# A gated block with experts: tile-by-tile rows, four weight buffers, another order in the up stage, and fourteen products ahead

## The chip, the cores and the metric

The kernel runs on one core of a Trainium2 chip. The metric is the device time of one execution in microseconds, as a median of several runs. A core has TensorE (products into the eight banks of PSUM), VectorE, ScalarE and GpSimd, and SyncE, which here issues most DMAs. Each engine works through its own list in order; between engines, semaphores tell when something is there.

## What is computed

`x` is 4 x 256 tokens of 512 values. `xn` is its layer norm. One branch is a projection with a mask: the smaller half of each row by magnitude is set to zero. The other is a mixture of 16 experts, two per token, and a shared expert. The result is `x + s * g`.

```python
xn = _layernorm(x)
# first branch (I = 1376)
s = silu(xn @ w_gate.T)
k = int(0.5 * I)
s[the k smallest |s| of each row] = 0
s = (s * (xn @ w_up.T)) @ w_down.T
# second branch
scores = softmax(xn @ router_w + router_b) + router_bias
# the best 2 of 4 groups, in them the best 2 of 16 experts
y = sum over the two experts of gate * ((silu(xn @ w1 + b1) * (xn @ w2 + b2)) @ w3 + b3)
z = (silu(xn @ sw1 + sb1) * (xn @ sw2 + sb2)) @ sw3 + sb3
g = silu(y + z)
out = x + s * g
```

Everything is float32. The large products are made from a rounded high part and the rest as a low part (`product3`: high by high, high by low, low by high); the experts' products are plain float32.

## The kernel before

The 1024 tokens are eight tiles of 128 (`NT`), in two halves of four (`HALF`). TensorE's list has these stages: the tiles are transposed to `xnT`; the gate products of all tiles come, one tile as three pieces of up to 512 columns (`NP_` = 3), with the router in the last piece; the shared expert (`shared_psum`); the up products of the tiles 0 to 7 (`project`, line 1148), which go to banks 0 to 2 and 3 to 5 by turns, so that tile t + 2 waits for VectorE's `multiply_up(t)` (line 990, semaphore `su_ready`); then the experts; then the down products of the tiles (`transpose_products`, `shared_third`, loop from line 1297).

The mask needs for each row the magnitude that half of its values lie under. It is searched by half of the tiles in five rounds (`search_start`, `count`, `narrow`): in a round each of the four tiles is compared with its current guess and counted, the first `BY_DVE` tiles on VectorE (line 874), the others on ScalarE (line 542); `narrow` then makes the next guess from all four counts. `largest_counted`, `exact_threshold` and `check_cut` find the exact limit. `check_cut` leaves the number of rows in which the search fell short in `bad`; GpSimd sums it over the partitions (`sum_bad`, line 464), and `general_search` (line 938) reads the sum into a register and branches over a long fallback. `apply_mask` then clears `s`, and ScalarE makes the magnitudes of the second half from the place that the first half leaves (`magnitude`, line 523). The first search lies beside the gate and shared products, the second beside the up products.

The experts work on 16 tiles of 128 gathered token rows (`FULL` = 16; further tiles only if the routing leaves partly filled ones, `n_extra`), in pairs. For tile j: GpSimd gathers its rows into one of four `xg_slots` (`gather_tokens`, line 454), TensorE transposes them, ScalarE copies `xgT`, TensorE makes h with w1 and w2 (`project_h`, line 1230), ScalarE takes silu, VectorE multiplies (`mul_h`, line 1047), TensorE makes y with w3 (`project_y`, line 1239), ScalarE copies it, SyncE stores it. TensorE's list of pair p is: transposes of both tiles, y of the pair before and h of this one by turns.

SyncE's list carries the weights (`serve_pair`, line 337): for tile j it waits for y of tile j - 2, loads w3 of tile j, waits for h of tile j, loads w12 of tile j + 2 into the same buffer unless the expert is the same (`load_w12`, line 313), waits for the copy of y of tile j - 2 and stores it. `w12` and `w3` have two buffers each. Between those steps it issues the four parts of the down weights (`load_down_part`). Their high parts are made by ScalarE in pairs 3 and 4, their low parts by GpSimd (seven chunks of 128 rows, line 472) and by VectorE (four, line 1078).

Space is shared by `overlay`: tensors of different stages lie at the same address. `xg_more` (slots 2 and 3) lies where `xnT_high` was, whose layout is by chunk of 128 input columns first and by token second; so gather 2 waits for all up products:

```python
elif j == 2:
    pool.wait_ge(S["up_psum"], NT * NP_)
```

The order of VectorE's list in the second search is, round by round, `count` of two tiles, `narrow`, `multiply_up(2 + n)`.

## Time and profile before

| | us |
|---|---|
| median of 3 runs | 323.52 (322.22 to 324.37) |
| the profiled execution, device time | 321.59 |
| its span, first to last instruction | 319.8 |
| TensorE busy | 294.0 (92%) |
| TensorE loading weights | 244.4 (76%) |
| VectorE busy | 209.4 (65%) |
| ScalarE busy | 131.5 (41%) |
| GpSimd busy | 81.4 (25%) |

The profile gives each instruction with its start from the span's beginning and its length; for TensorE the lengths of neighbours overlap, as products are pipelined, so the step from one start to the next tells its rate. It also gives, for idle time, what ended it, and for each stretch the clock that TensorE was granted (1.00 is full speed, 2.4 GHz; the lower level is half of it).

### The profile page before, as it was taken

How to read it: one execution, taken by the hardware profiler on the slowest of the kernel's cores; microseconds unless marked ns; L12 is line 12 of the kernel's file. 1: busy time of each engine (PE TensorE's matmuls, PEld its weight loads, DVE VectorE, ACT ScalarE, POOL GpSimd, SP SyncE). 2: the span in 40 equal slices, each digit the busy share in tenths (PEclk: the TensorE clock that was granted, in tenths of full speed). 3: DMA queues.
4: the chain of work that ended last, by engine and by line, in shares of the span. 5: the costliest groups of instructions: out<-in, count | busy, mean ns of one | idle time of the engine just before them, and what ended most of it. 6: DMA issues, size and time to landing. Idle time of an engine off the chain costs nothing.

```text
span 319.8 us, 4355 instructions
## 1 busy us (share of the span) xinstructions
PE 294.0 (92%) x1480; PEld 244.4 (76%) x1480; DVE 209.4 (65%) x446; ACT 131.5 (41%) x210; POOL 81.4 (25%) x82
## 2 busy tenths in 40 slices
PE   0799999999999999589998889899799999999995
PEld 0699888887888888478888677688588888887883
DVE  4964388999899979899998915412746435522531
ACT  2566553796692105544413419454352202220200
POOL 5529000278201100000006413227535222022000
PEclk9999999999999999969999979999989999999999
DMA  7929950000900620000003998964845543324200
GB/s 235 373 82 321 398 203 2 1 1 3 335 20 0 181 88 1 0 2 0 0 2 90 313 321 259 360 231 161 243 157 160 167 131 92 107 67 129 68 33 33
DMA packets 22055, 42.95 MB, mean 134 GB/s; under 512 B 3185, under 2 KB 5281, under 8 KB 22034
## 3 DMA queue, kind: packets, MB, share of 16 engines
q1 hardware_dynamic: 18898, 34.25, 31.1%
q0 software_dynamic: 3136, 8.43, 8.9%
q8 instruction: 11, 0.18, 0.2%
q14 instruction: 10, 0.08, 0.1%
HBM read 30.07 MB, written 12.61 MB: 133 GB/s over the span
## 4 chain that ended last, share of the span: by engine, by line
PE 68%; DVE 15%; DMA 8%; issue 3%; SPq 2%; ACT 2%; POOL 1%; DVEq 0%; ACTq 0%
PE bank L1135 18%; PE bank L1137 18%; PE bank L1136 18%; PE bank L1235 5%; DMA w<-expert_w 5%; PE bank L1244 3%; PE bank L1279 3%; DVE top L914 2%; DVE work L913 2%; DVE w_low L1002 2%; DVE work L874 2%; DVE s L977 2%; PE bank L1145 1%; DMA s<-x 1%; DMA xg_more<-xn_rows,slot_token 1%
## 5 line engine op out<-in xcount | busy, mean ns | idle before, releaser
L1135 PE MATMUL bank<-w_high,xnT_high 128*128 128x512 f32 (+2 forms) x192 | 73.1, 381 | 4.7 <-DVE s L996 4.6
L1136 PE MATMUL bank<-w_low,xnT_high 128*128 128x512 f32 (+2 forms) x192 | 72.8, 379 | 0.0
L1137 PE MATMUL bank<-w_high,xnT_low 128*128 128x512 f32 (+2 forms) x192 | 72.6, 378 | 0.0
L1135 PEld LDWEIGHTS bank<-w_high,xnT_high 128*128 128x128 f32 x192 | 37.0, 193 | 11.2 <-DVE s L996 4.9
L1136 PEld LDWEIGHTS bank<-w_low,xnT_high 128*128 128x128 f32 x192 | 37.0, 193 | 5.8
L1137 PEld LDWEIGHTS bank<-w_high,xnT_low 128*128 128x128 f32 x192 | 36.9, 192 | 5.7
L1235 PEld LDWEIGHTS bank<-xgT,w 128*128 128x128 f32 x256 | 32.1, 199 | 8.5 <-issue 7.0
L542 ACT ACTIVATE act_junk<-mag_rows,cur 128x1376 bf16<-128x1376 f32 x20 | 28.8, 1442 | 19.2 <-DVE cur L907 14.1
L1135 PE MATMUL bank<-w_high,sdT_high 128*128 128x512 f32 (+1 forms) x88 | 35.2, 400 | 0.0
L1137 PE MATMUL bank<-w_high,sdT_low 128*128 128x512 f32 (+1 forms) x88 | 34.8, 396 | 0.0
L1136 PE MATMUL bank<-w_low,sdT_high 128*128 128x512 f32 (+1 forms) x88 | 34.6, 393 | 0.0
L1235 PE MATMUL bank<-xgT,w 128*128 128x128 f32 x256 | 32.8, 284 | 0.8 <-DMA w<-expert_w 0.4
L874 DVE TENSOR_SCALAR_CACHE_REDUCE work<-mag_rows,cur 128x1376 bf16<-128x1376 f32 x20 | 32.9, 1644 | 0.5
L1113 DVE TENSOR_TENSOR y_sb<-mix_g,bank 128x512 f32<-128x512 f32 x8 | 5.5, 688 | 40.7 <-PE bank L1137 40.0
L459 POOL DMA_INDIRECT xg_more<-xn_rows,slot_token x8 | 9.5, 1193 | 66.0 <-PE bank L1137 50.9
L444 POOL DMA_INDIRECT slot_token_dram<-token_no,list_at x16 | 17.0, 1063 | 33.5 <-issue 33.5
L1051 DVE SCALAR_TENSOR_TENSOR hT<-bank,tile_b,sil 128x128 f32<-128x128 f32 x16 | 5.6, 350 | 28.4 <-ACT sil L644 27.6
L1244 PE MATMUL bank<-w,hT 128*128 128x512 f32 x32 | 17.5, 629 | 6.0 <-DMA w<-expert_w 6.0
L687 ACT ACTIVATE sdT_high<-bank 128x512 fp32r<-128x512 f32 (+1 forms) x24 | 11.7, 561 | 26.0 <-PE bank L1279 26.0
L1136 PEld LDWEIGHTS bank<-w_low,sdT_high 128*128 128x128 f32 (+1 forms) x88 | 16.7, 190 | 4.0
L1137 PEld LDWEIGHTS bank<-w_high,sdT_low 128*128 128x128 f32 (+1 forms) x88 | 16.5, 188 | 4.1
L1135 PEld LDWEIGHTS bank<-w_high,sdT_high 128*128 128x128 f32 (+1 forms) x88 | 16.7, 190 | 3.8
(204 smaller groups left out, 472.9 us busy)
## 6 DMA issues: line engine op xcount, KB each, us to landing
slot_y<-y_sb SPq DMA_DIRECT2D x1, 4096.0 KB, 17.9
w<-expert_w SPq DMA_DIRECT2D x16, 256.0 KB, 3.8
slot_y<-y_sb SPq DMA_DIRECT2D x16, 256.0 KB, 3.2
w<-expert_w SPq DMA_DIRECT2D x6, 512.0 KB, 5.0
s<-w_gate_t SPq DMA_DIRECT2D x2, 1024.0 KB, 10.8
xn_rows<-mag_rows SPq DMA_DIRECT2D x1, 2048.0 KB, 8.6
w_raw<-w_up_t SPq DMA_DIRECT2D x2, 1024.0 KB, 7.1
w_raw<-w_down_t SPq DMA_DIRECT2D x2, 1024.0 KB, 7.6
```

What stands on the lines that cost most here:

```text
L444: pool.indirect_dma_start(out=slot_token_dram, out_offset=bass.IndirectOffsetOnAxis(ap=list_at[k][:, t:t + 1], axis=0), in_=token_no[:, t: ...
L459: pool.indirect_dma_start(out=xg_slots[j % 4], out_offset=None, in_=xn_rows, in_offset=bass.IndirectOffsetOnAxis(ap=slot_token[:, j:j + 1] ...
L542: nc.scalar.activation(act_junk[:], mag[:, i, :], ACT.Sign, bias=cur[h][:, 0, i:i + 1], scale=-1.0, accum_out=signs[h][:, i:i + 1]).then_i ...
L687: nc.scalar.activation(sdT_high[:, t % 2, 4 * q * P:(4 * q + n) * P], bank[q][:, 0:n * P], ACT.Copy).then_inc(S["sdT_high_ready"], 1)
L874: step(V.tensor_scalar(junk, mag[:, i, :], cur[h][:, 0, i:i + 1], None, ALU.is_le, ALU.add, accum_out=counted[h][:, i:i + 1]))
L913: step(V.scalar_tensor_tensor(work[:], mag[:, i, :], low[h][:, 0, i:i + 1], mag[:, i, :], ALU.is_le, ALU.mult))
L1135: TE.matmul(dst, stat_high, mov_high, start=first, stop=False)
L1136: TE.matmul(dst, stat_high, mov_low, start=False, stop=False)
L1137: return TE.matmul(dst, stat_low, mov_high, start=False, stop=last)
L1235: ins = TE.matmul(bank[2 + b][:, m * P:(m + 1) * P], w12[:, b, (m * HC + k) * M:(m * HC + k + 1) * M], xgT[:, b, k * P:(k + 1) * P], start ...
L1244: TE.matmul(bank[4 + b][:], hT[:, b, :], w3[:, b, 0:H], start=True, stop=True).then_inc(S["y_psum"], 1)
L1279: ins = TE.transpose(bank[q][0:b - a, (k % 4) * P:(k % 4 + 1) * P], s[:, t, a:b], ident[:])
```

## The change

- `xnT_high` and `xnT_low` are laid out tile by tile. The shared products read four tiles of 128 columns as their moving operand, 2 KB apart.
- Gathers 2 and 3 wait for two up tiles and not for eight. `w12` gets two more buffers, which lie where the first four tiles of `xnT_low` were, and loads for tile j + 4. w3 is loaded only if the expert differs from that of tile j - 2.
- SyncE issues down parts 0 and 1 after the last up product and parts 2 and 3 after the first two h. Its pairs are written out one by one. The w12 loads past tile 15 only happen if there are further tiles.
- In the second search VectorE counts one tile and ScalarE three. `multiply_up(1)` comes ahead of `general_search(0)`, `multiply_up(2)` ahead of the second search, and `multiply_up(3 + n)` between count and narrowing of round n. No `largest_counted` stands between them any more; `mul_h` starts after the first of them.
- `bad` is summed by a product with ones on TensorE, after the first piece of up tile 2 and after pair 2.
- The high parts of the down weights are made chunk by chunk by ScalarE in pairs 3 to 7, all low parts by VectorE, and the first tile's down products wait for each chunk by itself.
- TensorE makes 14 products of `ones` and `ident`, which are read by nobody, ahead of its first transposes.

```diff
-    LISTED = SLOT_TILES + 2
+    LISTED = SLOT_TILES + 4
...
-    BY_DVE = (2, 2)
-    BY_POOL = IC - HALF
+    BY_DVE = (2, 1)
+    BAD_BANK = 6
+    WARM = 14
...
-            [("xnT_high", [P, HC, T], F32R)])
-        sdT_low, x_end, xnT_low = overlay([("sdT_low", [P, 2, IC * P], F32R), ("x_end", [P, 2, H], F32)],
-                                          [("xnT_low", [P, HC, T], F32R)])
+            [("xnT_high", [P, NT, HC, P], F32R)])
+        w12_more, sdT_low, x_end, xnT_low = overlay([("w12_more", [P, 2, W12], F32)],
+                                          [("sdT_low", [P, 2, IC * P], F32R), ("x_end", [P, 2, H], F32)],
+                                          [("xnT_low", [P, NT, HC, P], F32R)])
...
-            def load_w3(j, b):
-                e = expert_of(j)
-                sp.dma_start(w3[:, b, :], expert_w3[bass.ds(e * P, P), :]).then_inc(w3_loaded[b], 16)
-                return e
+            def load_w3(j, b, there=None):
+                e = expert_of(j)
+
+                def load():
+                    sp.dma_start(w3[:, b, :], expert_w3[bass.ds(e * P, P), :]).then_inc(w3_loaded[b], 16)
+
+                if there is None:
+                    load()
+                else:
+                    with sp.If(e == there):
+                        sp.sem_inc(w3_loaded[b], 16)
                     with sp.If(e != there):
                         load()
                 return e
...
-            def serve_pair(p):
+            def serve_pair(p, odd, coming=None):
                 for b in range(2):
                     j = p * 2 + b
+                    before_it = expert_of(j - 2)
                     sp.wait_ge(S["y_psum"], j - 1)
-                    there = load_w3(j, b)
-                    sp.wait_ge(S["h_psum"], j + 1)
-                    load_w12(j + 2, b, there)
+                    there = load_w3(j, b, before_it)
+                    if coming is None:
+                        sp.wait_ge(S["h_psum"], j + 1)
+                        load_w12(j + 4, odd * 2 + b, there)
+                    else:
+                        with sp.If(coming):
+                            sp.wait_ge(S["h_psum"], j + 1)
+                            load_w12(j + 4, odd * 2 + b, there)
                     sp.wait_ge(S["y_ready"], j - 1)
                     store_y(j - 2, b)
...
+            sp.wait_ge(S["up_psum"], 4 * NP_)
+            for b in range(2):
+                load_w12(2 + b, 2 + b)
...
+            sp.wait_ge(S["up_psum"], NT * NP_)
+            load_down_part(0)
+            load_down_part(1)
             for b in range(2):
                 sp.wait_ge(S["h_psum"], b + 1)
-                load_w12(b + 2, b, there[b])
-
-            load_down_part(0)
-            serve_pair(1)
-            load_down_part(1)
-            serve_pair(2)
+                load_w12(b + 4, b, expert_of(b))
             load_down_part(2)
             load_down_part(3)
-            with sp.Fori(3, FULL_PAIRS) as p:
-                serve_pair(p)
+            for p in range(1, FULL_PAIRS):
+                serve_pair(p, p % 2, None if p + 2 < FULL_PAIRS else n_extra > p + 2 - FULL_PAIRS)
...
-                    pool.wait_ge(S["up_psum"], NT * NP_)
+                    pool.wait_ge(S["up_psum"], 2 * NP_)
...
+            def high_down(k):
+                act.wait_ge(down_w_loaded[k // 4 if k < IC - 1 else 3], 16)
+                rows = slice(0, P if k < IC - 1 else I_LAST)
+                nc.scalar.activation(down(w_high)[rows, k, :], down(w_raw)[rows, k, :], ACT.Copy
+                                     ).then_inc(S["wd_high_ready"], 1)
...
+            for p in range(FULL_PAIRS):
+                pair(p, (p * 2 - 6, p * 2 - 5) if p >= 3 else ())
...
             check_cut(0)
+            multiply_up(1)
             general_search(0)
-            dve.wait_ge(S["su_ready"], NP_)
+            dve.wait_ge(S["su_ready"], 2 * NP_)
             for i in range(HALF):
                 apply_mask(0, i)
-                if i == 1:
-                    dve.wait_ge(S["s_masked"], 2)
-                    multiply_up(1)
             b3_low()
             dve.wait_ge(S["s_masked"], HALF)
+            multiply_up(2)
             search_start(1)
             for n in range(ROUNDS):
                 for i in range(BY_DVE[1]):
                     count(1, i)
+                multiply_up(3 + n)
                 narrow(1, n)
-                multiply_up(2 + n)
-            largest_counted(1, 0)
-            multiply_up(NT - 1)
-            largest_counted(1, 1)
...
+            LOW_AFTER = {9: (0, 1), 10: (2, 3), 11: (4,), 12: (5,), 13: (6,), 14: (7,), 15: (8,)}
+            for j in range(5 + HALF, FULL):
+                mul_h(j, j % 2)
+                for k in LOW_AFTER[j]:
+                    low_down(k)
...
             product_low(0)
+            low_down(IC - 2)
+            low_down(IC - 1)
...
+            for n in range(WARM):
+                TE.matmul(bank[5][:, 0:P], ones[:], ident[:], start=True, stop=True)
             for t in range(HALF):
                 transpose_rows(t)
...
-                        rows, cols = slice(c * P, (c + 1) * P), slice(half * BANK, (half + 1) * BANK)
-                        ins = product3(dst[:], sw12_high[:, m * HC + k, rows], sw12_low[:, m * HC + k, rows],
-                                       xnT_high[:, k, cols], xnT_low[:, k, cols], k == 0, k == HC - 1)
+                        rows, tiles = slice(c * P, (c + 1) * P), slice(half * HALF, (half + 1) * HALF)
+                        ins = product3(dst[:].rearrange("p (t m) -> p t m", t=HALF), sw12_high[:, m * HC + k, rows], sw12_low[:, m * HC + k, rows],
+                                       xnT_high[:, tiles, k, :], xnT_low[:, tiles, k, :], k == 0, k == HC - 1)
...
+            def sum_bad(h):
+                pe.wait_ge(bad_ready[h], 1)
+                TE.matmul(bank[BAD_BANK][:, 0:1], ones[:], bad[:], start=True, stop=True).then_inc(bad_summed[h], 1)
...
                     project(t, c, bank[3 * (t % 2) + c]).then_inc(S["up_psum"], 1)
+                    if t == 2 and c == 0:
+                        sum_bad(0)
...
             pair(1, 0, 1)
+            pair(2, 1, 0)
+            sum_bad(1)
+            pair(3, 1, 1)
```

## Rows read from the trace of the kernel before

**Rows 1.** The page's first line.
```profile
span 319.8 us, 4355 instructions
```

**Rows 2.** Stretches: length, then busy time (instructions) of PE, PEld, DVE, ACT, POOL; PEclk, DMA, GB/s.
```profile
79.50:102.10 22.60, 22.60 (x98) 18.22 (x98) 20.67 (x41) 14.99 (x18) 3.29 (x4) 1.00 0.37 126
102.10:132.20 30.10, 30.10 (x145) 25.62 (x143) 26.55 (x39) 8.49 (x12) 2.65 (x3) 1.00 0.23 72
132.20:136.90 4.70, 0.09 (x2) 0.02 (x1) 4.29 (x16) 2.39 (x5) 0.00 (x0) 0.79 0.00 0
...
169.20:225.90 56.70, 51.19 (x351) 42.56 (x350) 27.81 (x45) 27.23 (x49) 24.28 (x21) 0.97 0.75 251
225.90:233.90 8.00, 6.13 (x29) 4.44 (x28) 4.28 (x6) 2.55 (x6) 2.08 (x2) 0.79 0.82 256
233.90:316.00 82.10, 81.94 (x386) 66.81 (x385) 36.33 (x54) 18.32 (x32) 16.82 (x16) 1.00 0.33 103
```

**Rows 3.** TensorE's waits: who waited for whom, us in total, times, longest.
```profile
PE bank L1145 <- DVE mag_rows L748: 9.8, 1, 9.8
PE bank L1244 <- DMA w<-expert_w: 6.0, 3, 2.6
PE bank L1135 <- DVE s L996: 4.6, 1, 4.6
```

**Rows 4.** The chain of work, up stage: start, us on the chain.
```profile
142.17 0.23 PE bank L1135
```

**Rows 5.** VectorE in order of time: start, us, line, operation, [idle before, releaser].
```profile
118.14 0.16 DVE L936 TENSOR_REDUCE bad<-above 128x1 f32<-128x4 f32 x1
...
120.21 3.22 DVE L977 SCALAR_TENSOR_TENSOR s<-mag_rows,cut,s 128x1376 f32<-128x1376 f32 x2 [1.18 <-issue]
...
128.33 0.68 DVE L855 TENSOR_TENSOR b_stack<-y_sb,b_stack 17x512 fp32r<-17x512 f32 x1
...
136.14 1.72 DVE L996 TENSOR_TENSOR s<-s,bank 128x512 f32<-128x512 f32 x3
...
141.14 0.17 DVE L881 TENSOR_SCALAR cur<-signs 128x2 f32<-128x2 f32 x1
```

**Rows 6.** ScalarE in order of time: two counts of one round.
```profile
143.57 1.44 ACT L542 ACTIVATE act_junk<-mag_rows,cur 128x1376 bf16<-128x1376 f32 x1 [4.27 <-DVE cur L907]
...
145.20 1.44 ACT L542 ACTIVATE act_junk<-mag_rows,cur 128x1376 bf16<-128x1376 f32 x1
```

**Rows 7.** TensorE in order of time, experts: L1227 transposes, L1235 h, L1244 y.
```profile
170.59 3.84 PE L1235 MATMUL bank<-xgT,w 128*128 128x128 f32 x32 [0.32 <-ACT xgT L638]
...
185.96 3.43 PE L1235 MATMUL bank<-xgT,w 128*128 128x128 f32 x16
...
207.38 1.04 PE L1227 MATMUL bank<-ident,xg_more 128*128 128x128 f32 x8
...
209.12 1.95 PE L1235 MATMUL bank<-xgT,w 128*128 128x128 f32 x16
...
213.55 1.04 PE L1227 MATMUL bank<-ident,xg 128*128 128x128 f32 x8
```

**Rows 8.** DMA issues: count, KB each, median us to landing.
```profile
w<-expert_w SPq DMA_DIRECT2D x16, 256.0 KB, 3.8
...
w<-expert_w SPq DMA_DIRECT2D x6, 512.0 KB, 5.0
```

**Rows 9.** The chain of work on SyncE's queue, pair 3: register load and store.
```profile
192.22 0.27 SPq L311
...
193.10 0.34 SPq L335
```

**Rows 10.** The start in order of time: GpSimd's last constant, ScalarE's and TensorE's instructions.
```profile
4.04 0.29 POOL L418 TENSOR_SCALAR_AFFINE_SELECT before<-ones 128x128 f32<-128x128 f32 x1
...
19.98 0.47 ACT L518 ACTIVATE s<-bank 128x352 f32<-128x352 f32 x1
...
20.63 0.33 PE L1135 MATMUL bank<-w_high,xnT_high 128*128 128x368 f32 x1
```

More of the change, by code:

```diff
@@ L227, in gated_block_kernel @@
         xg_slots = [xg[:, 0, :], xg[:, 1, :], xg_more[:, 0, :], xg_more[:, 1, :]]
+        w12_slots = [w12[:, 0, :], w12[:, 1, :], w12_more[:, 0, :], w12_more[:, 1, :]]
         yk = [xg, xgT]
@@ L247, in gated_block_kernel @@
         out_stored, yk_loaded = pair_of("out_stored"), pair_of("yk_loaded")
-        w12_loaded, w3_loaded = pair_of("w12_loaded"), pair_of("w3_loaded")
+        w12_loaded, w3_loaded = [S[f"w12_loaded{n}"] for n in range(4)], pair_of("w3_loaded")
         xg_loaded = [S[f"xg_loaded{n}"] for n in range(4)]
@@ L311, in expert_of, with load_w12 @@
                 return sp.value_load(tile_expert[0:1, bass.ds(j, 1)], min_val=0, max_val=E - 1)
-            def load_w12(j, b, there=None):
+            def load_w12(j, slot, there=None):
                 e = expert_of(j)
                 def load():
-                    sp.dma_start(w12[:, b, :], expert_w12[bass.ds(e * P, P), :]).then_inc(w12_loaded[b], 16)
+                    sp.dma_start(w12_slots[slot], expert_w12[bass.ds(e * P, P), :]).then_inc(w12_loaded[slot], 16)
                 if there is None:
@@ L323, in load_w12 @@
                     with sp.If(e == there):
-                        sp.sem_inc(w12_loaded[b], 16)
+                        sp.sem_inc(w12_loaded[slot], 16)
+                    with sp.If(e != there):
+                        load()
[4 more added lines that the diff above has]
+                if there is None:
+                    load()
+                else:
+                    with sp.If(e == there):
+                        sp.sem_inc(w3_loaded[b], 16)
                     with sp.If(e != there):
@@ L355, in _ @@
             sp.dma_start(b3_all[E:E + 1, :], shared_b3).then_inc(S["b3_loaded"], 16)
-            there = [load_w12(b, b) for b in range(2)]
+            for b in range(2):
+                load_w12(b, b)
             for b in range(2):
                 load_w3(b, b)
+            sp.wait_ge(S["up_psum"], 4 * NP_)
+            for b in range(2):
+                load_w12(2 + b, 2 + b)
             def load_down_part(n):
@@ L462, in gather_tokens @@
                 ).then_inc(xg_loaded[j % 4], 16)
-            def sum_bad(h):
-                pool.wait_ge(bad_ready[h], 1)
-                pool.partition_all_reduce(bad_all[:], bad[:], P, bass.bass_isa.ReduceOp.add).then_inc(bad_summed[h], 1)
-            def low_down(k):
-                pool.wait_ge(S["wd_high_ready"], k // 4 + 1)
-                rows = slice(0, P if k < IC - 1 else I_LAST)
-                pool.tensor_tensor(down(w_low)[rows, k, :], down(w_raw)[rows, k, :], down(w_high)[rows, k, :].bitcast(F32),
-                                   ALU.subtract).then_inc(S["wd_split"], 1)
             for j in range(FULL):
                 gather_tokens(j)
-                if j == 1:
-                    sum_bad(0)
-                if j == 9:
-                    sum_bad(1)
-            for k in range(BY_POOL):
-                low_down(k)
             for q in range(PAIRS - FULL_PAIRS):
@@ L660, in pair @@
                         copy_y(p * 2 - 2 + b, b, None if second else p * 16 - 16)
-                    if parts:
-                        rows, chunks = DOWN_PARTS[parts[b]]
-                        act.wait_ge(down_w_loaded[parts[b]], 16)
-                        nc.scalar.activation(down(w_high)[rows, chunks, :], down(w_raw)[rows, chunks, :], ACT.Copy
-                                             ).then_inc(S["wd_high_ready"], 1)
                     silu_h(p * 2 + b, b)
+                    if down_rows:
+                        high_down(down_rows[b])
             n_extra = extra(act)
             act.wait_ge(S["tile_b12_ready"], 1)
-            for p in range(3):
-                pair(p)
-            for n in range(2):
-                pair(3 + n, parts=(2 * n, 2 * n + 1))
-            with act.Fori(5, FULL_PAIRS) as p:
-                pair(p)
+            for p in range(FULL_PAIRS):
+                pair(p, (p * 2 - 6, p * 2 - 5) if p >= 3 else ())
             with act.If(n_extra > 0):
@@ L690, in _ @@
             product_high(0)
+            high_down(IC - 1)
             for b in range(2):
@@ L942, in general_search @@
                 dve.wait_ge(bad_summed[h], 1)
-                step(V.tensor_copy(bad_i[h][:], bad_all[:]))
+                step(V.tensor_copy(bad_i[h][:], bank[BAD_BANK][:, 0:1]))
                 n_bad = dve.value_load(bad_i[h][0:1, 0:1], min_val=0, max_val=T)
@@ L1262, in _ @@
             pair(1, 0, 1)
-            with pe.Fori(1, FULL_PAIRS // 2) as r:
+            pair(2, 1, 0)
+            sum_bad(1)
+            pair(3, 1, 1)
+            with pe.Fori(2, FULL_PAIRS // 2) as r:
                 for odd in range(2):
```

57 lines of the change are left out of this document (25 added, 32 removed).

## The prediction
> **What bounds the kernel now.** I read the span, then the stretches, then TensorE's waits, then the instructions in order around each wait. The profiled execution has a span of 319.8 us [rows 1] in 321.59 us of device time, so 1.8 us lie around the span. TensorE sets the time almost everywhere: it is busy without a hole from 79.5 to 132.2 us, then comes a hole of 4.7 us; in the experts' stretch (169.2 to 225.9) 5.5 of 56.7 us are empty, in the passage after it 1.9 of 8.0; the down stage of 82.1 us has none [rows 2]. So only holes and slow stretches ahead of 233.9 us can be won; behind it 319.8 - 233.9 = 85.9 us stay.
>
> The reader is to see who ends each hole. The one at 132.2 waits for VectorE's product of tile 2 (4.6 us); three waits of 6.0 us in all are for an expert's w3 [rows 3]. A hole costs more than its length: the granted clock is 0.79 in the hole at 132.2 and in the passage [rows 2], and the sixteen products of tile 4, behind a hole of 2.6 us [rows 3], took 3.43 us, in step 1.95 [rows 7].
>
> **The up stage.** Four tiles take 30.1 us without a hole [rows 2], 7.52 each. With every product's release moved ahead, tile 0 still starts at 102.1 and tile 7 ends at 102.1 + 8 x 7.52 = 162.3, plus 0.3 for the new sum of bad on TensorE: 162.6. That holds if VectorE multiplies tile t before TensorE needs its bank for t + 2. It does: bad is ready at 118.3, so tile 1's 1.7 us (as long as tile 2's) end at 120.0 [rows 5]. TensorE reaches the sum after tile 2's first of three pieces, 117.1 + 2.8 = 119.9, and has it by 120.4; the cast and the branch (1.2 of idle time ahead of the masks [rows 5]) bring the masks to 121.8. Four masks at 1.6 end at 128.3, where they ended before too, as tile 1's product no longer stands between them. Then b3's 0.7, and tile 2 from 129.0 to 130.6, ahead of TensorE's need at 132.5. Five short steps later (twelve make 2.43, below) the second search counts, at 131.4.
>
> That search is now paced by ScalarE, which counts three tiles a round and not two. One count takes 1.63 (143.57 to 145.20) [rows 6], three 4.9, and 0.1 to hand over. A narrowing takes 2.43 (141.14 on VectorE to 143.57 on ScalarE) [rows 5, 6]; the first has ten steps for twelve, 2.0; the last isn't waited for. Rounds: 5 x 4.9 + 4 x 0.1 + 2.0 + 3 x 2.43 = 34.2, so ScalarE is free at 165.6. VectorE has 1.7 of count (a pass like a mask's) and 1.7 of multiplying inside ScalarE's 4.9: the multiplying costs nothing there; with that cover gone, 1.7 us a round would show. A round of 7.4 keeps step with a tile of 7.52.
>
> So the new wait is this: TensorE transposes pair 0 at 162.6 and then waits for ScalarE's copy, queued behind the counts. The first expert product comes 0.65 after ScalarE is free (a copy of 512 columns, near b3's 0.7 for as many [rows 5]), at 166.2, where it was at 170.6 [rows 7]: 4.4 us won, of the 6.6 that TensorE wins. The idle time is again 2.6 us. From nothing to 3.43 - 1.95 for each of two tiles, I charge the cold clock 1.7, near one tile.
>
> **The experts.** In step a pair takes 213.55 - 207.38 = 6.15 us [rows 7]: eight transposes and a y are 1.74, so 0.87 each, and an h 1.77. Gathers 2 and 3 move from the end of the up stage to tile 2 of it, and the first four w12 are there ahead, so nothing of pair 1 waits. The kernel loads 16 w3 of 256 KB and 6 w12 of 512 KB [rows 8]: six means that the expert changes once, at tile 8, with two loads past the end. Afterwards it is 4 w3 (two first, tiles 8 and 9) and 8 w12 (four first, tiles 8 to 11): 2 MB less. With the loads go the w3 waits, those of tiles 2, 6 and 15. SyncE's list gets a register load and two branches longer a tile. Its skipped w12, from the register load behind the h it waited for to the store, took 0.88 (192.22 to 193.10) [rows 9]; with a skipped w3 (0.8), one more load (0.27 and its arithmetic, 0.45) and the store itself (0.45) that is 2.6 us a tile, with a real load 3.1, against 3.07 that a tile lasts. SyncE holds step, but not everywhere: behind y of tile 6 it does w3 of tile 8 (0.8), waits for h at 1.8, skips (0.9), stores and loads (0.9): at 3.6 it looks at y of tile 7, done at 2.6. So w3 of tile 9 is issued 2.0 us after that y, and lands 3.8 later [rows 8], where 5.3 are free: 0.5 us of wait.
>
> VectorE has four largest of two passes each (13 us), four masks (6.5) and 11 subtractions of 512 columns at 0.7, as b3's [rows 5]: 7.7; it was busy 27.8 of 56.7 us there, ScalarE 27.2 with its roundings [rows 2]. The subtractions lie one or two a tile under TensorE's 3.07; the last two follow the first product split, 6 us ahead of the chunk that reads them. With that cover gone they would cost 1.4. GpSimd loses its seven; nobody waits for it.
>
> Sum: 166.2 + two h 3.5 + cold 1.7 + 7 x 6.15 + second bad 0.35 + 0.5 = 215.3 against 225.9 [rows 2]. Then transposes 1.2, two y 1.7, transposes 1.2: down products at 219.5 against 233.9, as the last w3 wait and its slow clock are gone. **Gain 14.4 us**: 4.4 at the first expert product, 6.1 in the pairs, 3.9 in the passage. Span 305.4, device time of such an execution 307.2. The median of the runs shown, 323.52, lies 1.9 above the profiled one; I predict a median, so 323.5 - 14.4 = 309.1.
>
> **The fourteen products ahead.** TensorE idles for 9.8 us at the start [rows 3]. Fourteen products are 28 passes, as each h product of float32 is two: at 0.12 to 0.21 each [rows 7] 3.4 to 6.0 us, ending between 7.8 and 10.4 if they start when the constants are made, near 4.4 [rows 10]. They can bring the router's first products forward; but tile 3's needs ScalarE's output of tile 0, there at 20.45, and began at 20.63 [rows 10]: at most 0.2 comes through. At worst the first transposes start 0.6 late. I take nothing, bounds -0.2 and +0.6. The two more columns of the expert list are worth 0.1 under a wait of VectorE: nothing.
>
> **Tile-by-tile rows.** The shared products now stream four runs of 128 columns, 2 KB apart, for 512 in a row. No row shows such an operand. Below: nothing, 0.235 each as in [rows 4]. Above: as if each run were a product of its own, the nearest being an expert's transpose of 128 columns at 0.13 [rows 7], four 0.52, so 0.285 more on each of 96 products, 27 us. I take nothing: the same words in runs that are long still.
> The Trainium skill, "Advanced Engine Details and Errata", section Memory Cachelines, says under PSUM that any non-contiguous pattern slows matmuls significantly, and that every two consecutive elements should lie together. By the first clause the sum would come out as the fourth rival, by the second as forecast; no run so far shows which.
>
> **The rivals.**
> (1) The forecast, 309, from 305 to 313.
> (2) SyncE's list becomes the bound. For: 3.1 us with a load against 3.07. Against: only four tiles of the loop have a w12 load. If a skip cost as much as a load, a tile would take 0.6 more, over ten tiles 6 us: 315.
> (3) The holes return under another name: VectorE's largest delay each hT. For: while they run, VectorE gives an hT only every 3.2 + 0.35 us, so a pair takes 7.1. Against: only four tiles have one. If all seven pairs took 7.1 it would be 6.7 us: 316.
> (4) Slower: the four runs. It decides from 14.4 / 96 = 0.15 us a product on; at the full 0.285 it is 309.1 + 27 = 336.
> (5) The change does nothing that counts: VectorE's chain sets the up stage as before, and each w3 wait becomes a wait for stores. Both the 4.4 and the 10 us must be lost: 323.
>
> **How the numbers follow.** (1) 0.72, (2) 0.08, (3) 0.10, (4) 0.04, (5) 0.06. The low end is the forecast without the cold 1.7, the 0.5 and 0.2, less what runs spread: 305. The high end reaches to (2) and (3): 316. Outside are (4), (5) and some of each end, 0.15 in all. A measurement tells 1%, 3.2 us: faster by more 0.90, within it 0.06, slower 0.04.
>
> **What would show it.** TensorE without a hole from 102 to 162.6; the shared stage still 22.6 us; one idle time of 2.6 us ahead of the first expert product, ended by ScalarE; counts in threes, rounds of 7.4; pairs of 6.15; four w3 and eight w12; down products from 219.5 on, 82 us long. It would be wrong if TensorE waited for hT or w3 in each pair, if stores landed late, or if the shared stage grew.

## The result and the profile after

The changed kernel takes 311.75 us, a median of four runs (310.17 to 314.14), beside 322.95 us for the kernel before on the same chip: a ratio of 0.9655, 95% interval 0.9582 to 0.9727. The gain is 11.2 us; 14.4 was forecast, and the time lies 2.65 us above the predicted 309.1 and inside the range. The profiled execution took 311.48 us, its span is 309.7; the forecast for it was 307.2 and 305.4. Of the runs below, the one in which each expert's number is read once has its profile from a slower execution (314.83 us), so that only the order of events is read from it.

The page's span, then the stretches of [rows 2], cut at the new borders (length, busy time and instructions of PE, PEld, DVE, ACT, POOL; PEclk, DMA share, GB/s):

```profile
span 309.7 us, 4368 instructions
```

```profile
79.50:102.10 22.60, 22.60 (x98) 18.19 (x97) 20.88 (x38) 14.61 (x16) 2.84 (x4) 1.00 0.37 126
102.10:132.20 30.10, 30.10 (x148) 25.83 (x147) 27.77 (x43) 8.61 (x13) 4.14 (x4) 1.00 0.31 89
132.20:162.60 30.40, 30.40 (x151) 26.16 (x149) 22.88 (x69) 20.18 (x27) 0.00 (x0) 1.00 0.10 35
164.40:219.50 55.10, 50.21 (x342) 41.86 (x343) 31.38 (x50) 25.42 (x53) 14.47 (x11) 0.97 0.64 213
219.50:223.60 4.10, 4.10 (x29) 3.09 (x27) 3.44 (x7) 3.89 (x9) 0.00 (x0) 1.00 0.18 66
223.60:305.80 82.20, 82.13 (x388) 66.93 (x386) 36.70 (x54) 17.66 (x31) 16.71 (x16) 1.00 0.33 106
```

Two of the three holes of [rows 2] are gone: the up stage is busy from 102.1 to 162.6 without a gap, and so is the passage. The shared stage is as long as before, and the down stage still takes 82 us. What is left is inside the experts: 4.9 of 55.1 us are empty, hardly less than the 5.5 of before. TensorE's waits, as in [rows 3] (who waited for whom, us in total, times, longest):

```profile
PE bank L1253 <- ACT y_sb L652: 2.9, 1, 2.9
PE bank L1244 <- ACT xgT L639: 2.3, 3, 1.7
PE bank L1253 <- DVE hT L1049: 1.3, 2, 0.7
```

No wait of the up stage is in the list any more. The longest is put down to ScalarE's copy of y (line 652), which in its turn waits for a store; that is only half of it, as the rows below show. TensorE in order of time shows where (start, us, line; in brackets the idle time before and what ended it):

```profile
164.44 3.84 PE L1244 MATMUL bank<-xgT,w 128*128 128x128 f32 x32 [1.67 <-ACT xgT L639]
...
172.49 1.12 PE L1253 MATMUL bank<-w,hT 128*128 128x512 f32 x2 [0.67 <-DVE hT L1049]
...
179.64 1.12 PE L1253 MATMUL bank<-w,hT 128*128 128x512 f32 x2 [0.66 <-DVE hT L1049]
...
195.83 1.04 PE L1236 MATMUL bank<-ident,xg_more 128*128 128x128 f32 x8
199.77 1.12 PE L1253 MATMUL bank<-w,hT 128*128 128x512 f32 x2 [2.90 <-ACT y_sb L652]
201.07 3.63 PE L1244 MATMUL bank<-xgT,w_more 128*128 128x128 f32 x16 [0.18 <-ACT xgT L639]
...
207.18 1.04 PE L1236 MATMUL bank<-ident,xg 128*128 128x128 f32 x8
...
219.51 1.36 PE L1291 MATMUL bank<-ident,s 128*128 128x128 f32 x11
```

The transposes (line 1236) mark the pairs: their steps are 6.4, 7.13, 7.52, 6.20, 6.87, 11.35, 6.16 and 6.17 us for pairs 0 to 7. Pair 5 (195.83 to 207.18) alone is 5.2 us over the forecast 6.15. Its hole of 2.90 us costs more than its length, for the sixteen products behind it take 3.63 us, in step 1.95: the granted clock is 0.53 from 201.1 to 204.6 us, so most of it at the lower level (1.2 GHz). The chain of work runs there through SyncE's queue and a store (start, us on the chain):

```profile
189.00 0.27 SPq L312
...
189.93 0.81 SPq L312
...
192.41 0.36 SPq L319
...
192.82 6.26 DMA slot_y<-y_sb
```

Line 312 loads an expert's number into a register, line 319 issues a load of w12. SyncE's list is on the chain from 179.0 to 192.8 us without a pause. The store behind the load lands after 6.26 us.

The store is not all that is late. The product at 199.77 is y of tile 8. By the program it waits for hT of tile 8 (there at 195.2), for the copy of y of tile 6, which frees its bank, and for w3 of tile 8. ScalarE's copies of tiles 6 and 7, then SyncE's issue of that w3 and its time to landing:

```profile
194.00 0.60 ACT L652 ACTIVATE y_sb<-bank 128x512 f32<-128x512 f32 x1 [2.27 <-DMA slot_y<-y_sb]
...
199.16 0.60 ACT L652 ACTIVATE y_sb<-bank 128x512 f32<-128x512 f32 x1 [3.78 <-DMA slot_y<-y_sb]
...
195.62 0.35 SPq L333 DMA_DIRECT2D w<-expert_w  x1
...
w<-expert_w SPq DMA_DIRECT2D x1, 256.0 KB, 4.0
```

The copy of tile 6 ended at 194.6. The one at 199.16 is that of tile 7, which this product does not need; the wait was put down to it because it came last. The w3 landed at 195.62 + 4.0 = 199.6, and that let the product go. What hangs on the late copy, and so on the store, is the copy of `xgT` behind it, for which the next product waits 0.18 us. So two things are late, and land some half a microsecond apart: the store of y of tile 5 at 199.1 and w3 of tile 8 at 199.6.

The DMA issues, as in [rows 8] (count, KB, median us to landing):

```profile
slot_y<-y_sb SPq DMA_DIRECT2D x16, 256.0 KB, 2.6
...
w<-expert_w SPq DMA_DIRECT2D x4, 512.0 KB, 3.9
w_more<-expert_w SPq DMA_DIRECT2D x4, 512.0 KB, 4.7
...
w<-expert_w SPq DMA_DIRECT2D x4, 256.0 KB, 4.0
```

Eight w12 and four w3, as forecast, but four of the w12 (tiles 8 to 11) are issued in 12.4 us, at 180.03, 184.17, 188.12 and 192.41, and the w3 of tiles 8 and 9 close behind, at 195.62 and 199.17. The four stores right behind the four w12 land after 4.3, 4.7, 5.4 and 6.3 us. The stretches show how full the DMA engines are then:

```profile
180.00:184.00 4.00, 4.00 (x29) 3.29 (x28) 2.54 (x14) 1.53 (x4) 0.33 (x1) 1.00 0.84 271
184.00:188.00 4.00, 4.00 (x28) 3.18 (x27) 2.73 (x3) 2.00 (x5) 2.47 (x2) 1.00 0.68 215
188.00:192.00 4.00, 3.56 (x27) 2.73 (x26) 2.55 (x3) 2.35 (x5) 1.86 (x2) 1.00 0.90 264
192.00:196.00 4.00, 4.00 (x33) 3.52 (x32) 1.29 (x3) 1.37 (x3) 1.01 (x1) 1.00 0.84 272
196.00:200.00 4.00, 1.10 (x9) 0.87 (x8) 0.80 (x1) 0.84 (x3) 1.91 (x2) 1.00 0.91 314
200.00:204.00 4.00, 3.82 (x15) 2.99 (x15) 1.55 (x3) 1.99 (x5) 0.00 (x0) 0.62 0.54 191
```

### The profile page after: what moved, and what is told of

Read it like the earlier page. It is cut to its first block, busy times and chain, and to the rows that moved or that the text cites. A ratio compares the mean times of both kernels' runs of the same rounds, so it can differ in the third digit from the quotient of the medians.

```text
span 309.7 us, 4368 instructions
## 1 busy us (share of the span) xinstructions
PE 293.3 (95%) x1512; PEld 245.6 (79%) x1512; DVE 201.0 (65%) x443; ACT 138.1 (45%) x227; POOL 71.7 (23%) x73
## 4 chain that ended last, share of the span: by engine, by line
PE 71%; ACT 9%; DVE 9%; DMA 5%; SPq 4%; issue 3%; DVEq 0%; ACTq 0%
PE bank L1137 19%; PE bank L1139 19%; PE bank L1138 19%; ACT act_junk L543 7%; PE bank L1244 5%; PE bank L1291 3%; PE bank L1253 3%; DMA s<-w_gate_t 3%; SPq L312 2%; DMA slot_y<-y_sb 2%; DVE s L979 2%; DVE work L915 1%; DVE top L916 1%; PE bank L1236 1%; PE bank L1303 1%
## 5 line engine op out<-in xcount | busy, mean ns | idle before, releaser
L1137 PE MATMUL bank<-w_high,xnT_high 128*128 128x512 f32 (+2 forms) x192 | 71.8, 374 | 1.7 <-DVE xnT_low L724 1.0
L1139 PE MATMUL bank<-w_high,xnT_low 128*128 128x512 f32 (+2 forms) x192 | 71.5, 372 | 0.0
L1138 PE MATMUL bank<-w_low,xnT_high 128*128 128x512 f32 (+2 forms) x192 | 71.5, 372 | 0.0
L543 ACT ACTIVATE act_junk<-mag_rows,cur 128x1376 bf16<-128x1376 f32 x25 | 36.1, 1442 | 14.9 <-DVE cur L909 8.7
L1137 PEld LDWEIGHTS bank<-w_high,xnT_high 128*128 128x128 f32 x192 | 36.0, 188 | 8.2 <-DVE xnT_low L724 1.6
L478 POOL DMA_INDIRECT xg<-xn_rows,slot_token x8 | 10.3, 1282 | 66.3 <-PE bank L1236 50.1
L876 DVE TENSOR_SCALAR_CACHE_REDUCE work<-mag_rows,cur 128x1376 bf16<-128x1376 f32 x15 | 24.7, 1646 | 0.5
L496 POOL DMA_INDIRECT xg<-slot_y,slot_of x8 | 7.6, 956 | 64.3 <-DVE mix_g L1103 36.8
L1244 PEld LDWEIGHTS bank<-xgT,w_more 128*128 128x128 f32 x128 | 17.0, 209 | 4.4 <-issue 2.4
L1244 PEld LDWEIGHTS bank<-xgT,w 128*128 128x128 f32 x128 | 15.2, 192 | 5.6 <-ACT xgT L639 4.0
```

What stands on the lines that cost most here:

```text
L478: pool.indirect_dma_start(out=xg_slots[j % 4], out_offset=None, in_=xn_rows, in_offset=bass.IndirectOffsetOnAxis(ap=slot_token[:, j:j + 1] ...
L496: pool.indirect_dma_start(out=yk[k][:, t % 2, :], out_offset=None, in_=slot_y, in_offset=bass.IndirectOffsetOnAxis(ap=slot_of[k][:, t:t + ...
L543: nc.scalar.activation(act_junk[:], mag[:, i, :], ACT.Sign, bias=cur[h][:, 0, i:i + 1], scale=-1.0, accum_out=signs[h][:, i:i + 1]).then_i ...
L876: step(V.tensor_scalar(junk, mag[:, i, :], cur[h][:, 0, i:i + 1], None, ALU.is_le, ALU.add, accum_out=counted[h][:, i:i + 1]))
L1137: TE.matmul(dst, stat_high, mov_high, start=first, stop=False)
L1138: TE.matmul(dst, stat_high, mov_low, start=False, stop=False)
```

## The experiments

My first theory for pair 5 was the order in the queue: the store stands behind a w12 load of 512 KB. Its rival was that SyncE's list is late by itself. When the runs on the store and on the register loads gave neither theory what it asked for, a third took their place, a backlog: four w12, stores, gathers and w3 all fall into 180 to 200 us. For the rest of the time the question was whether the up stage or the fourteen products carry more or less than their terms. Each ratio is to the kernel before on the same chip, with its 95% interval. That kernel's median went from 321.88 to 324.75 us between the rounds, so a difference between the medians of two rounds is no surer than that.

**The two halves of the change.** The kernel before with the new order of the up stage alone (one tile counted on VectorE, the products moved), and the changed kernel with the old order:

```diff
-    BY_DVE = (2, 2)
+    BY_DVE = (2, 1)
...
+            multiply_up(1)
             general_search(0)
```

> The kernel before with the up stage's part of the change alone: VectorE counts one tile and ScalarE three, multiply_up in the new places, no largest_counted between them; two weight buffers, gathers, down weights, the sum of bad on GpSimd and the layout as before. Theory 1: TensorE has no hole at 132 and the first expert product comes at 165 and not at 170.6, but gathers 2 and 3 still wait for the last up product and w3 and the down parts are loaded as before, so that 3 to 5 us are left at the end: 317.5 to 319.5. Rival: the experts' waits on DMA swallow it all (no more than 1 us): 321 to 323.

> The changed kernel with the up stage's part undone (two counts each, multiply_up as before, largest_counted between); buffers, loads, gathers, down weights and the sum of bad as changed. Theory 1: TensorE waits 4.6 us again at 132 and runs at the low clock behind it; the first expert product comes at 170 and the time rises by 5 to 6.5 us, to 316.5 to 318. Rival: the later experts find their loads further ahead, the hole of pair 5 shrinks, and only 2 us are lost: 313 to 314.

The first took 318.02 us, 0.981 (0.9729 to 0.989), the second 317.5 us, 0.9786 (0.9703 to 0.9869). By these ratios the halves are worth 6.1 and 6.9 us alone (0.019 and 0.0214 of 322.95), 13.0 in all, and 11.2 together: each keeps most of its worth beside the other, and as each figure is sure to about 2.6 us, the 1.8 between them says nothing. TensorE's waits in the up part alone:

```profile
PE bank L1240 <- DMA w<-expert_w: 6.1, 3, 2.4
PE bank L1231 <- DMA w<-expert_w: 2.8, 2, 2.1
```

and without it:

```profile
PE bank L1143 <- DVE s L998: 5.4, 2, 4.9
...
PE bank L1259 <- DMA w<-expert_w: 3.4, 2, 1.7
```

So the order of VectorE and ScalarE removes the hole of the up stage, and the rest (buffers, skipped loads, earlier gathers, the down weights' new places, not taken apart here) shortens the waits for weights, as the prediction had it. Without the up part the experts start 7.7 us later than in the changed kernel (first h at 172.13 and 164.44), and TensorE still waits for the w3 of tiles 8 and 9: these come late however the up stage is ordered.

**The fourteen products.** `WARM = 0` in place of 14.

> The changed kernel without the 14 products ahead (WARM = 0). By the forecast they are worth nothing to 0.2 us, as tile 3's router product waits for ScalarE anyway. The trace of the changed kernel says more: its router products begin at 13.03 and not at 13.66, its shared products at 78.97 and not at 79.49: 0.5 us. Theory 1: without them the time grows by 0.3 to 0.7 us and the first six router products are 0.31 apart again. Rival: they are worth over 1.5 us, as the whole clock of the first stage hangs on them.

It took 312.49 us, 0.9692 (0.963 to 0.9754). The difference to the changed kernel, 0.7 us, is inside both intervals. The start without them (TensorE in order of time):

```profile
9.56 3.65 PE L1147 MATMUL bank<-ident,mag_rows 128*128 128x128 f32 x16 [9.56 <-DVE mag_rows L750]
12.86 0.66 PE L1137 MATMUL bank<-w_high,xnT_high 128*128 128x368 f32 x1
```

and with them, in the changed kernel:

```profile
4.13 6.10 PE L1163 MATMUL bank<-ident,ones 128*128 128x128 f32 x28 [4.13 <-POOL before L437]
10.07 1.91 PE L1147 MATMUL bank<-ident,mag_rows 128*128 128x128 f32 x16
13.03 0.43 PE L1137 MATMUL bank<-w_high,xnT_high 128*128 128x368 f32 x1 [1.05 <-DVE xnT_low L724]
```

The sixteen transposes take 1.91 us and not 3.65, but they start 0.5 us later, behind the products, and the router's first product then waits 1.05 us for VectorE: what the transposes gain is handed over to a wait. The first shared product starts at 78.81 without the products and at 78.89 with them, pair 0's transposes at 161.66 and 161.74. So nothing of them is left there, and the 0.5 us that I had read off against the kernel before is not theirs. The profiled execution without them is longer in pair 5 alone, 13.18 us for 11.35: with the same expert code, that pair differs by almost 2 us from one execution to another.

**The store ahead of the load.** In SyncE's turn of a tile the wait for the copy of y and its store stand before the wait for h and the w12 load.

```diff
                     there = load_w3(j, b, before_it)
+                    sp.wait_ge(S["y_ready"], j - 1)
+                    store_y(j - 2, b)
...
-                    sp.wait_ge(S["y_ready"], j - 1)
-                    store_y(j - 2, b)
```

> The changed kernel with one edit: in SyncE's list for a pair the store of y of tile j - 2 stands ahead of the w12 load for tile j + 4, not behind it. Theory A (queue order): in the changed kernel the store of y of tile 5 is issued 0.4 us behind a 512 KB load of w12 and lands 6.3 us later, where 2.6 is the median; ScalarE's copy waits for it 3.8 us, TensorE 2.9 us, and the h behind it runs at the low clock. With the store ahead of the load it lands in about 3 us, pair 5 shrinks from 11.35 us to under 7, and the time falls by 4 to 5 us, to 306.5 to 308. Theory B (SyncE's list itself is too slow: 3.9 to 4.3 us a tile with a load, as register loads take up to 1.05 us there): the store comes a little earlier, but a tile with a load still takes about 4 us of SyncE, the stores still fall behind, and no more than 1.5 us is won (310 to 311).

It took 310.59 us, 0.9613 (0.9541 to 0.9685): not told apart from the changed kernel, and not the 306.5 to 308 that the theory of the store's place asked. TensorE's wait under ScalarE's name is gone, and waits for w3 stand in the list:

```profile
197.35 1.12 PE L1253 MATMUL bank<-w,hT 128*128 128x512 f32 x2 [1.43 <-DMA w<-expert_w]
...
202.42 1.12 PE L1253 MATMUL bank<-w,hT 128*128 128x512 f32 x2 [2.16 <-DMA w<-expert_w]
203.38 3.35 PE L1244 MATMUL bank<-xgT,w_more 128*128 128x128 f32 x16
```

Pair 5 lasts 11.6 us. These two w3 are issued at 193.46 and 197.92 and land after 3.8 and 4.3 us, near the median: they are late because SyncE comes to them late, the first 2.8 us behind the y of tile 6 (at 190.6). Of the two late things of the changed kernel, moving the store takes away one, and the other sets the pair.

**Each expert's number read once.** SyncE keeps the register of a tile's expert instead of loading it up to three times.

```diff
-                    before_it = expert_of(j - 2)
+                    kept = isinstance(p, int)
+                    before_it = known[j - 2] if kept else expert_of(j - 2)
...
-                        load_w12(j + 4, odd * 2 + b, there)
+                        known[j + 4] = load_w12(j + 4, odd * 2 + b, there)
```

> The changed kernel with one edit: SyncE reads the expert of each tile into a register once and keeps it, so that two of three register loads a tile go; the order of loads and stores stays. Theory A (queue order): the store still stands behind the w12 load of its tile and lands 5 to 6 us later; SyncE is 1 us earlier a tile, so at most 2 us are won (309.5 to 311). Theory B (the list is too slow): a tile with a load falls from 4 us to about 2.7, the stores keep step, pair 5 shrinks to under 7 us, time 306.5 to 308.

It took 310.64 us, 0.9626 (0.9565 to 0.9687), not told apart from the changed kernel either; a list that is late by itself asked for 306.5 to 308. In the order of events SyncE issues the w3 of tile 8 at 193.39, well ahead of pair 5's transposes (196.31), in the changed kernel only just (195.62 and 195.83), and yet TensorE's longest wait in pair 5 is for that w3. A shorter list alone does not cure it; what share the list has in the loss stays open.

**Without the four loads.** The w12 of tiles 8 to 11 are not loaded (their products use what lies in the buffer).

```diff
                     with sp.If(e != there):
-                        load()
+                        sp.sem_inc(w12_loaded[slot], 16)
```

> The changed kernel, leaving out the w12 loads that follow a change of expert (tiles 8 to 11 keep the weights of tiles 4 to 7; SyncE's list keeps its register loads and branches and raises the semaphore instead). Theory A (the loads hold up the stores in the queue): stores land in 2.6 to 3 us in every pair, pair 5 is near 6.2 us, time 306 to 307.5. Theory B (the list is too slow by itself): a tile still takes SyncE over 3.1 us in pairs 2 and 3, stores are still late, time about 310. Register loads of 0.8 to 1.05 us, if they stand only beside DMA traffic, should fall to 0.27 to 0.4 here.

It took 307.27 us, 0.9542 (0.9468 to 0.9616), from two runs: 4.5 us under the changed kernel by the medians, 3.6 by the ratios. Pair 5 comes to 7.66 us and pair 4, at 6.16, is in step; one wait of 1.0 us for w3 is left, and the granted clock stays at 1.00 from 180 to 204 us:

```profile
198.19 1.12 PE L1253 MATMUL bank<-w,hT 128*128 128x512 f32 x2 [1.00 <-DMA w<-expert_w]
199.14 1.95 PE L1244 MATMUL bank<-xgT,w_more 128*128 128x128 f32 x16
```

So the four loads cost 4.4 us in this trace: 3.7 of the 5.2 that pair 5 is over, and the 0.7 of pair 4. They cost SyncE time as well: its turn from store to store is 3.10 us here (188.46 to 191.56), and w3 of tile 8 is issued 2.4 us behind the y of tile 6 and not 4.8. The run doesn't tell that from the transfers' own delay. One expectation missed: a register load still takes 1.02 us (at 192.53).

**Two w12 buffers.** Loads for tile j + 2, as in the kernel before.

```diff
-                        load_w12(j + 4, odd * 2 + b, there)
+                        load_w12(j + 2, b, there)
```

> The changed kernel with two w12 buffers as before: two first loads, the load for tile j + 2 behind h of tile j, so that a change of expert costs two loads of 512 KB (tiles 8 and 9, issued in pair 3) and not four (tiles 8 to 11, in pairs 2 and 3). Theory A (the hole of pair 5 is a backlog of loads): 1 MB less in 180 to 200 us, the hole of 2.9 us and the low clock behind it shrink, 1 to 3 us are won: 308.5 to 310.5. Rival: four buffers are what keeps h from waiting; with two, h of tiles 8 and 9 waits for w12, issued one pair ahead and landing 5 us later, and nothing is won or 1 to 2 us are lost: 311.5 to 313.5.

It took 313.26 us, 0.967 (0.9587 to 0.9754): the rival's time, not the backlog's 308.5 to 310.5. Now only two w12 are loaded late, those of tiles 8 and 9, but each only when the h of tiles 6 and 7 is done, and TensorE waits for both:

```profile
193.52 2.05 PE L1241 MATMUL bank<-xgT,w 128*128 128x128 f32 x16 [1.50 <-DMA w<-expert_w]
198.71 2.48 PE L1241 MATMUL bank<-xgT,w 128*128 128x128 f32 x16 [2.28 <-DMA w<-expert_w]
```

The four buffers buy time ahead of a load and pay with two loads more: tiles 0 to 7 use two experts by turns, and tiles 8 to 15 two others, so tiles 2 and 3, and again 10 and 11, load what tiles 0 and 1, 8 and 9 have already brought.

**h between the two passes.** VectorE multiplies h between the passes of `largest_counted`, not after both.

```diff
-                largest_counted(1, i)
+                step(V.scalar_tensor_tensor(work[:], mag[:, i, :], low[1][:, 0, i:i + 1], mag[:, i, :], ALU.is_le, ALU.mult))
                 mul_h(i, i % 2)
+                step(V.max(top8[:, i, :], work[:]))
```

> The changed kernel with VectorE's mul_h of tiles 0 to 3 between the two passes of each largest_counted, not behind both. In the changed kernel pairs 1 and 2 take 7.1 and 7.5 us, as y of tiles 1 and 3 waits 0.7 us each for hT. Theory 1: pairs 1 and 2 shrink to about 6.2 and 6.5 us; 1.5 to 2 us are won in the trace ahead of pair 3. If that comes through, the time is 309.5 to 310.3. Rival (the backlog of loads sets pair 5): SyncE and the stores don't come earlier, TensorE's wait in pair 5 grows by what was won, and the time stays within 0.5 us of 311.7.

It took 312.26 us, 0.9639 (0.956 to 0.9718), so nothing that can be told. Pair 1 is in step (6.16 us), but TensorE now stands at the sum of bad:

```profile
183.91 0.38 PE L1217 MATMUL bank<-bad,ones 128*128 128x1 f32 x2 [1.61 <-DVE bad L938]
```

and in pair 5 there is still a hole of 3.0 us, which again ends with the w3 of tile 8 (issued at 196.01, landed 4.4 us later, y at 200.57).

**Buffers by half of the tiles.** If both readings of the w12 loads hold, the cure is four buffers that serve other tiles: 0 and 1 for tiles 0 to 7, 2 and 3 for tiles 8 to 15, the latter filled beside the up products, and each load skipped where the expert is that of tile j - 2. The following kernels compute all of the reference, and each contains the one before it.

```diff
-                load_w12(2 + b, 2 + b)
+                load_w12(FULL // 2 + b, 2 + b)
...
-                        load_w12(j + 4, odd * 2 + b, there)
+                        load_w12(j + 2, slots + b, there)
...
-                    project_h(p * 2 + b, b, odd * 2 + b, round4 * 16 + 16)
+                    project_h(p * 2 + b, b, slots + b, p * 16 + 16 - slots * FULL_PAIRS * 4)
```

> The changed kernel with its four w12 buffers used otherwise: buffers 0 and 1 serve tiles 0 to 7, buffers 2 and 3 serve tiles 8 to 15 and are filled where those of tiles 2 and 3 were, beside the up products. A load is left out where the expert is that of tile j - 2, so on these inputs, whose tiles 0 to 7 want two experts and 8 to 15 two others, four w12 loads are issued and not eight, and none at 180 to 196 us. My theory (the backlog in one queue at 180 to 200 us makes the long pair 5, 11.35 us): pair 5 about 7.7 us, ScalarE's waits for stores under 1 us, no slow clock at 200 to 205, time 307.3 us (306 to 309), like the run that left those loads out. Rival (SyncE's own list is late, whatever is in the queue): pair 5 stays above 10 us and the time at 310 to 312. Rival (the loads that come earlier disturb the up stage or the stores): first h later than 165.0 us.

It took 306.76 us, 0.9515 (0.9445 to 0.9586), 5.0 us under the changed kernel by the medians, 4.5 by the ratios; from pair 0's transposes to the down stage's the traces differ by 5.1 (52.65 and 57.77). TensorE in pair 5 (195.33 to 202.01, 6.68 us):

```profile
195.33 1.04 PE L1236 MATMUL bank<-ident,xg_more 128*128 128x128 f32 x8
196.63 1.12 PE L1253 MATMUL bank<-w,hT 128*128 128x512 f32 x2 [0.26 <-DMA w<-expert_w]
197.59 1.95 PE L1244 MATMUL bank<-xgT,w_more 128*128 128x128 f32 x16
...
202.01 1.04 PE L1236 MATMUL bank<-ident,xg 128*128 128x128 f32 x8
```

The first h is in place too: the transposes of pair 0 start at 161.83, in the changed kernel at 161.74. SyncE is on time here: it issues w3 of tile 8 1.0 us behind the y of tile 6, and w3 of tile 9 2.0 us behind that of tile 7 (192.02 and 195.67; y ends at 191.0 and 193.7). Its turns of pair 3 hold no w12 step at all in this kernel, so list and transfers are relieved together.

With the store moved ahead on top of that:

> The kernel by halves, and in each tile's turn of SyncE the store of y ahead of the wait for h. Backlog theory: without the loads a store is not held up by anything long, so this adds nothing: 307 us (306 to 308.5), stores' median landing 2.1 to 2.6 us. Rival (the store's place is what hurt): 1 to 2 us faster than by halves alone, pair 5 at 6.2 us.

306.29 us, 0.9502 (0.9428 to 0.9576): the same, as the backlog has it. Then two more w3 buffers for tiles 8 to 15, loaded after the last up product:

```diff
+            for b in range(2):
+                load_w3(FULL // 2 + b, 2 + b)
             load_down_part(0)
```

> The kernel before it, and two more w3 buffers for tiles 8 to 15, loaded right after the last up product, so that no expert load at all is issued between 165 and 220 us on these inputs. The run without the late w12 loads still waited 1.0 us for w3 at 198 us: by the backlog theory this goes, pair 5 comes to 6.2 to 6.7 us and the time to 306 us (305 to 307.5). Rival (half a MB more ahead of the down weights at 163 us delays the gathers of pairs 1 and 2): pair 1 or 2 grow by 1 us or more and the time stays at 307.

306.68 us, 0.9497 (0.942 to 0.9573), 0.7 over what I expected. Pair 5 is in step now, 6.16 us, but only 0.2 us of wait for w3 had been left, and TensorE waits 0.4 us for bad. So the same again. Last, VectorE's order: h between the two passes, the sum of bad behind pair 3, h of tiles 6 and 7 ahead of the masks:

```diff
-            sum_bad(1)
             pair(3, 1, 1, 0, 0)
+            sum_bad(1)
...
             mul_h(5, 1)
+            mul_h(6, 0)
+            mul_h(7, 1)
             general_search(1)
```

> The kernel before it, and VectorE's order in the experts: h of a tile is multiplied between the two passes of largest_counted, the sum of bad stands behind pair 3 of TensorE's list and not behind pair 2, and h of tiles 6 and 7 is multiplied ahead of the masks. If the waits for hT in pairs 1 and 2 (0.67 and 0.66 us) and for bad are a matter of order, pairs 1 to 3 come to 6.2 us each, some 1.5 to 2.5 us in all: 304 us (303 to 305.5). Rival (VectorE has too much to do until 183 us, and order only moves the wait): the waits come back at bad or at the hT of pair 4, and the time is that of the kernel without this, 306.

304.53 us (303.86 to 305.02), 0.9441 (0.9372 to 0.951): 18.6 us under the kernel before and the fastest of all. All of TensorE's waits from 160 to 225 us are these:

```profile
PE bank L1250 <- ACT xgT L642: 1.7, 1, 1.7
PE bank L1259 <- DVE hT L1052: 0.2, 1, 0.2
```

The slowest of its runs lies under the fastest of the kernel without this order (305.52). The order of h that gave nothing in the changed kernel is worth, with the later sum and the h of tiles 6 and 7 ahead of the masks, 2.1 us here by the medians; pairs 1 to 3 take 6.17, 6.66 and 6.31 us. There its gain was met by the wait for bad and, later, by the hole of pair 5; with the loads out of the way and bad asked for later, only 0.2 us of wait stands behind it.

## Why the prediction was right, and where not

**The up stage** went as worked out: no hole from 102.1 on, rounds paced by ScalarE's three counts. A round takes 7.25 us (ScalarE's first counts of the last three rounds start at 144.62, 151.86 and 159.11) where 7.4 was forecast, the search counts at 130.5 and not at 131.4, and the first expert product starts at 164.4 and not at 166.2: 1.8 us too careful.

**The idle time ahead of it** was named rightly (ended by ScalarE's copy) but was 1.67 us for 2.6. The 1.7 us for a cold clock behind it were a mis-sized term: the two h took 3.84 us at a granted clock of 1.00, and the next transposes followed 3.67 us after their start, where 5.2 had been charged.

**The shared stage** did not feel the rows of four tiles: 22.60 us before and after. That rules out the fourth rival. The Trainium skill, "Advanced Engine Details and Errata", section Memory Cachelines, says under PSUM that any non-contiguous pattern slows matmuls significantly. For a moving operand of four runs of 128 float32, 2 KB apart (`xnT`, which is not in PSUM), this trace shows no slowing; it agrees with the other clause there, that every two consecutive elements should be contiguous.

**The fourteen products** were worth nothing that can be measured, as taken.

**The passage** took 4.1 us, as worked out (223.6 - 219.5), and the down stage its 82.

**The step that failed** is "SyncE holds step" with the 0.5 us of wait for w3 of tile 9. I laid out SyncE's instructions one by one, 3.1 us for a turn with a load, and let each transfer land after its median of [rows 8], as if the others were not there. In fact SyncE takes 4.14, 3.95 and 4.29 us from one of the four w12 loads to the next; in each of these turns one register load takes 0.81 to 1.05 us and not 0.27. So it issues w3 of tile 8 4.8 us behind the y of tile 6, where I had it within 0.8, and to w3 of tile 9 5.0 us behind the y of tile 7, where I had 2.0. The two w3 then land after 4.0 and 3.6 us, near the median of 3.8; it is their issue that is late. With the stores it is the landing: loads, stores and gathers move 5.3 MB between 180 and 200 us (five stretches of 4 us, mean 267 GB/s), and the store behind the last load lands after 6.26 us and not 2.6. Both together make pair 5 last 11.35 us. The 2 MB fewer are a sum over all the tiles; in this stretch the changed kernel has all its late loads. The pairs from the first h to the down stage's transposes took 55.1 us where 49.1 were forecast. Of the 6.0, pair 5 is 5.2, pair 4 0.7, pairs 1 and 2 2.0 (beyond the sum of bad); pair 4's comes from ScalarE, which waits 1.98 us for a store ahead of its copy at 189.38. From this go off the 1.5 of clock that was not paid and the 0.5 that was charged already.

**The rivals.** The second (SyncE) and third (largest delays hT) each came true in a part: the third in pairs 1 and 2, with waits of 0.67 and 0.66 us and pairs of 7.13 and 7.52 (the latter with the sum of bad) where it names 7.1, but not in all seven; the second in pair 5, where SyncE comes 4.8 us behind the y it should follow. It is not the whole of it: with fewer register loads nothing was won that can be told, with an earlier store neither, and without the loads, which weigh on the list and on the other transfers at once, the loss goes. That the four loads are the cause is shown; how it divides between list and transfers is not. The sum came out no further off by luck: 1.8 and 1.5 us of caution at the first h, and the 0.5, stood against 8.0 us of excess in the pairs: 4.2 of the 4.3 us between 307.2 and the 311.48 of the profiled execution.

## What to carry to other kernels

Cost a transfer, and the list of the engine that issues it, by what else they carry in the same microseconds, and count what a buffer scheme loads, not only how early: buffers dealt out by tile number held each expert twice, and dealing them by the tiles that share an expert took some 5 us off. A reordering that gains nothing (h between two passes) can gain once the wait behind it is gone, so it is worth a second try after the main hole is closed. Where a cure moves the hole from one transfer to another, two things were late at once: look at every semaphore the product waits for, not only at the one that the profile names. Here less to load in that stretch helped both.

## What the runs showed of the hardware

TensorE's granted clock stayed at 1.00 behind the idle time of 1.67 us ahead of the first expert product (32 products in 3.84 us), and behind those of 0.67 and 0.66; behind the hole of 2.90 us it was 0.53, and sixteen products took 3.63 us for 1.95. In the run with two buffers sixteen products behind a hole of 1.50 us took 2.05 us at 1.00, and behind one of 2.28 us 2.48 at 0.81.

Stores of 256 KB issued right behind loads of 512 KB landed after 4.3, 4.7, 5.4 and 6.3 us, with the DMA engines busy 0.68 to 0.91; the median was 2.6 us in that run and 2.2 in the one with buffers by half of the tiles.

A register load on SyncE took 0.27 us at 189.00 and 0.81 at 189.93, in the same list, while the DMA engines were busy to 0.90. In the run without the four loads one still took 1.02 us (at 192.53, DMA engines at 0.72 from 192 to 196). What makes it longer is not shown.
